# One kernel, one core: the slot loop of the mixture FFN written out, 23 slots in a row

## The chip, the cores and the metric

The kernel runs on one core of a Trainium2 chip. A core has five engines, each with its own stream of instructions: PE (matrix multiply, with PEld as the row of its weight loads), DVE (vector), ACT (scalar, activation functions), POOL (general work, here above all indirect DMAs) and SP (which only issues DMAs and waits). They are kept in step by semaphores: an instruction waits until a counter has reached a value, and others raise it when they end. The program is written engine by engine; no scheduler reorders it.

The metric is the device time of one execution in microseconds. The kernel before took 529.15 us in the median of three runs (528.42 to 531.01). Its profile is one more execution, of 528.83 us.

## The reference

Eight sequences of 256 tokens with 128 numbers each go through attention a, the FFN, attention b and the same FFN once more. Each adds to x what it computes from the normalised x:

```python
x = x + _L0_attn_a_ref(_layernorm(x), ...)
x = x + _L0_ffn_ref(_layernorm(x), ...)
x = x + _L0_attn_b_ref(_layernorm(x), ...)
x = x + _L0_ffn_ref(_layernorm(x), ...)

def _L0_ffn_ref(x, w_gate, b_gate, W1, b1, W2, b2):
    logits = x_flat @ w_gate + b_gate            # 2048 tokens, 8 experts
    probs = softmax(logits)
    route_p = max(probs); route_idx = argmax(probs)
    h = relu(x_flat @ W1[e] + b1[e])             # 128 -> 512, for every expert e
    y = h @ W2[e] + b2[e]                        # 512 -> 128
    return y[route_idx, token] * route_p
```

All data are float32. Which expert a token goes to is known only when the kernel runs.

## The kernel before

The kernel computes the FFN for the chosen expert of each token alone. While the tokens are normalised, POOL scatters their rows to DRAM (`rows`), each expert's tokens into a region of its own. Then the rows are worked off in **slots** of 128 rows, each slot belonging to one expert. 2048 tokens make 16 full tiles, and each of 8 experts may leave a last tile partly filled, so there are 16 + 8 - 1 = 23 slots, always. DVE writes two small tables: `expert`, the expert number of each slot, and `row`, where its rows begin.

Five engines work on a slot, three slots at a time in different phases. This is the part that the change touches, `ffn_tiles` on each engine with its function `step(s, ...)`:

- SP reads `row` and loads the slot's rows, 128 x 129 numbers, into `xg` (L384, L386). It has a loop of its own, two slots per turn, which waits until the buffer before last has been copied out.
- ACT copies the expert's first weights into one of two `W1s` buffers (L940), two slots ahead, and turns half of the hidden layer into `hT` (L952).
- PE, in step s: transposes the rows of slot s+1 into a PSUM bank (L1392), does the first matmuls of slot s (L1402, four of them), then the second matmuls of slot s-1 (L1412, four). There is one bank for the transpose, so the next transpose waits until DVE has copied the last one out.
- DVE, in step s: marks the token numbers of slot s+1 (`token`, L668), copies its transposed rows into `xgT` (L670), does the other half of `hT` of slot s (L675), then adds b2 to the result of slot s-1 and so writes `yo` (L684). There are two `yo` buffers; before writing one DVE waits for the scatter out of it two slots earlier.
- POOL scatters `yo` by the token numbers to DRAM (`slots`, L1130).

Every instruction whose weights or biases depend on the expert needs the expert number in a register of its engine. A `value_load` reads it from the table: a TENSOR_LOAD, some register work and a check that the number is in range. PE and ACT read what they need in every step (L1384, L939, L948). DVE needs two numbers in step s, that of slot s for b1 and that of slot s-1 for b2. The one it has read for slot s (L664) it gives back as `held`, and the next step uses it as the number of the slot before; only where `held` is None does it read that one too (L662).

The helper `slot_steps` (L323) calls `step` for an engine. The steps -1 to 2 and 21 to 23 are written out. Between them stands a loop of three turns with six steps each (L330). Six is a multiple of two, so the buffers' parity is known in the text; the slot's number is not, so the counts that semaphores are waited for and the places in the tables are computed in registers in each step. `held` cannot go around the loop's end: it is None at the head of a turn and behind the loop. All engines but SP use this helper, and both FFN stages do.

Of the kernel before, what the change touches and what calls it, by code (L numbers as in the profile page):

```python
# [34 lines left out]
SLOTS = NT + NE - 1  # L35
# [4 lines left out]
TURN = 6  # L40
# [34 lines left out]
def build(nc, x_in, Mq_in, Mk_in, Mv_in, wq_in, wdown_in, wkup_in, wvup_in, wo_in,  # L75
          wg_in, bg_in, W1_in, b1_in, W2_in, b2_in, cst_in, sel_in, out, xs_dram):
    with ExitStack() as ctx:
# [244 lines left out]

        def slot_steps(eng, step, last):  # L323


            held = None
            for s in range(-1, 3):
                held = step(s, s % TURN, held)
            each = TURN
            with eng.Fori(0, (SLOTS - 5) // each) as k:  # L330
                held = None
                for i in range(each):
                    held = step(k * each + (3 + i), (3 + i) % TURN, held)
            held = None
            for s in range(SLOTS - 2, last + 1):
                held = step(s, s % TURN, held)

        x_view = x_in.rearrange("b (u p) d -> p (b u) d", p=P)
        out_view = out.rearrange("b (u p) d -> p (b u) d", p=P)
# [81 lines left out]
        def _(dve):  # L421
# [233 lines left out]
            def ffn_tiles(n):  # L655
# [3 lines left out]
                def step(s, turn_at, held):  # L659
# [26 lines left out]
                    return e  # L686

                slot_steps(dve, step, SLOTS)

            def ffn_add(n, c):  # L690
# [177 lines left out]
        def _(act):  # L868
# [63 lines left out]
            def ffn_tiles(n):  # L932

                f = ffn[n]

                act.wait_ge(f["table"], 1)

                def weights(s, par):
                    e = act.value_load(expert[0:1, bass.ds(s, 1)], min_val=0, max_val=NE - 1)  # L939
                    act.copy(W1s[:, par, :], W1[:, bass.ds(e, 1), :].squeeze(1)).then_inc(f["w"], 1)  # L940

                weights(0, 0)
                weights(1, 1)

                def step(s, turn_at, held):
                    par = turn_at % 2
                    if live(s):
                        e = act.value_load(expert[0:1, bass.ds(s, 1)], min_val=0, max_val=NE - 1)  # L948
                        act.wait_ge(f["h"], s + 1)
                        waits(act, f["y"], s - 1)  # L950
                        for c in range(MC // 2):
                            last = act.activation(hT[:, par, c, :], hidden(par, c), ACT.Relu,  # L952
                                                  bias=b1[:, bass.ds(e, 1), c:c + 1].squeeze(1))
                        last.then_inc(f["hTa"], 1)
                    if live(s) and live(s + 2):
                        weights(s + 2, par)

                slot_steps(act, step, SLOTS - 1)
# [84 lines left out]
        def _(pool):  # L1043
# [78 lines left out]
            def ffn_tiles(n):  # L1122

                f = ffn[n]

                def step(s, turn_at, held):
                    if live(s):
                        pool.wait_ge(f["yo"], s + 1)
                        pool.sem_inc(f["go"], 1)
                        pool.indirect_dma_start(out=y_dram, out_offset=bass.IndirectOffsetOnAxis(token[:, turn_at, :], 0),  # L1130
                                                in_=yo[:, turn_at % 2, :], in_offset=None
                                                ).then_inc(f[f"out{turn_at % 2}"], 16)

                slot_steps(pool, step, SLOTS - 1)
# [567 lines left out]
```

## Time and profile before

| | before |
|---|---|
| runs, median (lowest to highest) | 529.15 us (528.42 to 531.01) |
| the profiled execution | 528.83 us |
| its span, first to last instruction | 527.0 us |
| instructions | 15113 |
| PE busy | 400.9 us (76%) |
| DVE busy | 322.4 us (61%) |
| ACT busy | 241.4 us (46%) |
| POOL busy | 217.0 us (41%) |
| slots of the first FFN, about | 182 to 227 us |
| slots of the second FFN, about | 467 to 511 us |

The span is what the rows below are counted in; 1.8 us of the execution lie around it. Busy time counts an engine's work on data. Reads of registers, branches, waits and the issuing of DMAs are not busy time: an engine can be late although its busy share is small, because its stream of instructions is taken up by these. In the chain of waits such pieces carry a q (DVEq). "issue" is time in which an engine waited for nothing that the profile shows.

### The profile page before, as it was taken

To read this page: it belongs to the slowest core of one execution; us is meant where nothing else is said; L and a number is where in the kernel's file an instruction comes from. 1 tells how busy PE (TensorE), PEld (TensorE's weight loads), DVE (VectorE), ACT (ScalarE), POOL (GpSimd) and SP (SyncE) were. 2 spreads that over 40 slices of the span, in tenths; PEclk is the share of its full clock that TensorE was granted. 3 is DMA by queue.
4 is the path that set the end of the run, shared out by engine and by line. 5 is a ranking of instruction groups with operands and counts; after the bars stand their busy time and mean duration, and the time that the engine had idled before them with its cause. 6 is when DMAs were issued, how large, how long until landed. Compare 5 with 4: busy or idle time off the path is not lost.

```text
span 527.0 us, 15113 instructions
## 1 busy us (share of the span) xinstructions
PE 400.9 (76%) x4962; PEld 319.2 (61%) x4963; DVE 322.4 (61%) x1153; ACT 241.4 (46%) x575; POOL 217.0 (41%) x313
## 2 busy tenths in 40 slices
PE   2858879999863699946466899899898876299990
PEld 1736667788652589933135567667666664188990
DVE  2554567888856345527864676685777656545553
ACT  1464663666520355511134666567557440145540
POOL 4042334555554244432566056246351344224441
PEclk9987999999775599985577999999999997589996
DMA  8999800000000122221000000000000000012215
GB/s 249 273 219 296 267 2 8 8 10 10 11 22 20 26 62 60 60 76 31 0 1 2 1 1 2 1 0 0 0 1 3 12 26 27 26 42 61 60 54 169
DMA packets 43297, 29.04 MB, mean 55 GB/s; under 512 B 7184, under 2 KB 39312, under 8 KB 43120
## 3 DMA queue, kind: packets, MB, share of 16 engines
q1 hardware_dynamic: 37488, 21.69, 14.7%
q0 software_dynamic: 2496, 5.13, 2.8%
q10 hardware_dynamic: 3264, 1.57, 1.0%
q8 instruction: 29, 0.48, 0.4%
q14 instruction: 20, 0.16, 0.1%
HBM read 13.23 MB, written 15.16 MB: 54 GB/s over the span
## 4 chain that ended last, share of the span: by engine, by line
PE 54%; DVE 17%; issue 8%; DMA 8%; ACT 6%; POOL 3%; DVEq 2%; SPq 1%; POOLq 0%; ACTq 0%
PE bank L1274 6%; PE S L1402 6%; PE S L1315 5%; PE bank L1412 4%; DMA slots<-yo,token 3%; PE S L1488 3%; PE bank L1441 3%; ACT E L990 3%; PE bank L1291 3%; PE S L1489 3%; PE bank L1501 2%; PE bank L1464 2%; PE bank L1301 2%; PE bank L1433 2%; PE bank L1234 2%
## 5 line engine op out<-in xcount | busy, mean ns | idle before, releaser
L897 ACT ACTIVATE E<-S,nmax 128x256 f32<-128x256 f32 x128 | 59.2, 479 | 50.0 <-DVE nmax L529 50.0
L1130 POOL DMA_INDIRECT slots<-yo,token x46 | 44.0, 958 | 73.9 <-DVE yo L684 72.5
L1087 POOL TENSOR_TENSOR vs<-Va,rden 128x512 f32<-128x512 f32 x32 | 33.2, 1039 | 68.1 <-DVE rden L566 49.9
L990 ACT ACTIVATE E<-S 128x1536 f32<-128x1536 f32 x32 | 46.4, 1451 | 25.4 <-PE S L1492 25.4
L1402 PE MATMUL S<-xgT,W1s 128*128 128x128 f32 x368 | 54.5, 294 | 1.6 <-DVE xgT L670 1.3
L744 DVE TENSOR_REDUCE nm<-bank 128x2 f32<-128x512 f32 x64 | 41.2, 686 | 16.2 <-PE bank L1464 16.2
L1402 PEld LDWEIGHTS S<-xgT,W1s 128*128 128x128 f32 x368 | 47.8, 203 | 4.7 <-issue 2.6
L952 ACT ACTIVATE hT<-S,b 128x128 f32<-128x128 f32 x92 | 28.9, 364 | 45.8 <-PE S L1402 45.7
L1412 PE MATMUL bank<-W,hT 128*128 x368 | 49.7, 279 | 0.2
L529 DVE TENSOR_REDUCE nmax<-S 128x4 f32<-128x1024 f32 x32 | 39.0, 1219 | 16.1 <-PE S L1315 15.5
L1412 PEld LDWEIGHTS bank<-W,hT 128*128 128x128 f32 x368 | 45.6, 195 | 0.5 <-issue 0.5
L1315 PE MATMUL S<-QT,keys 64*128 64x256 f32 x256 | 39.8, 432 | 0.7 <-DVE Va L416 0.5
L1228 PE MATMUL bank<-cst,xnb 128*128 128x128 f32 x44 | 12.3, 378 | 36.5 <-DVE xnb L450 26.2
L1488 PE MATMUL S<-QT,keys 128*128 128x256 bf16 x128 | 35.8, 279 | 0.3
L940 ACT COPY W1s<-W 128x512 f32 x46 | 28.4, 618 | 15.8 <-issue 7.9
L1489 PE MATMUL S<-mT,sel 128*128 128x256 bf16 x128 | 35.6, 278 | 0.0
L668 DVE TENSOR_TENSOR token<-xg,pad 128x1 uint32<-128x1 f32 x46 | 7.4, 160 | 45.3 <-PE S L1402 23.5
L1228 PEld LDWEIGHTS bank<-cst,xnb 128*128 128x128 f32 x44 | 5.8, 180 | 42.0 <-DVE xnb L450 20.2
L675 DVE TENSOR_SCALAR hT<-S,b 128x128 f32<-128x128 f32 x92 | 27.8, 344 | 4.1 <-PE S L1402 4.1
L1065 POOL DMA_INDIRECT rows<-yg,pos x20 | 19.6, 980 | 22.0 <-DVE pos L489 16.8
L1491 PE MATMUL S<-QT,keys 128*128 128x128 bf16 x128 | 28.4, 222 | 0.0
L1492 PE MATMUL S<-mT,sel 128*128 128x128 bf16 x128 | 28.4, 222 | 0.0
(177 smaller groups left out, 978.2 us busy)
## 6 DMA issues: line engine op xcount, KB each, us to landing
rows<-zeros SPq DMA_DIRECT2D x1, 8768.0 KB, 33.9
xg<-rows SPq DMA_DIRECT2D x46, 64.5 KB
W<-in_L_ffn_W SPq DMA_DIRECT2D x1, 2048.0 KB, 10.1
x<-in_L_attn_a_x SPq DMA_DIRECT2D x4, 256.0 KB, 3.9
yg<-in_select SPq DMA_DIRECT2D x1, 1024.0 KB, 8.9
yg<-slots SPq DMA_DIRECT2D x8, 128.0 KB, 3.5
yg<-slots ACTq DMA_DIRECT2D x8, 128.0 KB, 3.9
slots<-yo,token POOLq DMA_INDIRECT x46
```

The source lines that it names most:

```text
L529: dve.tensor_reduce(nmax[:, hp, :], S4[:, 2 * (hp % 2):2 * (hp % 2) + 2, :] .rearrange("p h (c q) -> p h c q", c=2), AX.X, ALU.max, negate ...
L744: dve.tensor_reduce(nm[:, 1, h0:h0 + 2], pb[2 + d][:, :].rearrange("p (h k) -> p h k", h=2), AX.X, ALU.max, negate=True).then_inc(bs["max" ...
L897: last = act.activation(E[:, hp, h, c, :], S[hp % 2][:, h, c * T:(c + 1) * T], ACT.Exp, bias=nmax[:, hp, k:k + 1], accum_out=den[:, hp, k: ...
L990: act.activation(Eb[:, q % 2, :, :], S4[:, 0:3, :], ACT.Exp, scale=SCALE_B).then_inc(bs["exp"], 1)
L1087: pool.tensor_tensor(vs[:, q, :, :, :], v, r, ALU.mult).then_inc(a_vs, 1)
L1130: pool.indirect_dma_start(out=y_dram, out_offset=bass.IndirectOffsetOnAxis(token[:, turn_at, :], 0), in_=yo[:, turn_at % 2, :], in_offset=None
L1274: last = pe.matmul(dst[64 * h:64 * h + 64, j * P:(j + 1) * P], M[:, jq * KA:(jq + 1) * KA], xb[:, p, h * P:(h + 1) * P], start=True, stop= ...
L1315: last = pe.matmul(S[hp % 2][:, h, c * T:(c + 1) * T], KH[rows, p, hp, 4 * c:4 * c + 4, :], QT[rows, p, :, hp * RT:(hp + 1) * RT], start=T ...
L1402: last = pe.matmul(hidden(par, c), W1s[:, par, c * P:(c + 1) * P], xgT[:, par, :], start=True, stop=True)
L1412: last = pe.matmul(pb[2 - par][:, 0:D], hT[:, 1 - par, c, :], W2[:, bass.ds(e, 1), c, :].squeeze(1), start=(c == 0), stop=(c == MC - 1))
L1488: pe.matmul(dst, kT[:, p, n, h, 0:P], qT[:, p, n, :], start=True, stop=False)
L1489: pe.matmul(dst, sel[:, hh, :], mT[:, :, :], start=False, stop=True)
```

## The change

The loop is gone. All steps from -1 to the last are written out on PE, DVE, ACT and POOL, in both FFN stages, with the slot's number as a constant:

```diff
         def slot_steps(eng, step, last):
 
-
-            held = None
-            for s in range(-1, 3):
-                held = step(s, s % TURN, held)
-            each = TURN
-            with eng.Fori(0, (SLOTS - 5) // each) as k:
-                held = None
-                for i in range(each):
-                    held = step(k * each + (3 + i), (3 + i) % TURN, held)
-            held = None
-            for s in range(SLOTS - 2, last + 1):
-                held = step(s, s % TURN, held)
+            for s in range(-1, last + 1):
+                step(s, s % TURN, None)
```

The functions `step` are as they were. What a step gives back is not used any more, and each is called with None. SP's loop over the gathers does not go through this helper and stays. The lines below the helper are ten lower in the changed file: L684 becomes L674.

DVE, one step within a turn of the loop before. `xg`, `xgT`, `hT` and `yo` are the tiles named above, `S` is the PSUM of the hidden layer and `f0_` begins the semaphores of the first FFN:

```order
L664 REGISTER_ALU
L664 TENSOR_LOAD expert
L664 ISA x2
L666 REGISTER_ALU
L668 ISA [waits f0_h,f0_xt]
L668 TENSOR_TENSOR token<-xg,pad 128x1
L670 COPY xgT<-bank 128x128
L675 ISA [waits f0_y,f0_h]
L675 TENSOR_SCALAR hT<-S,b 128x128
```

The same step in the changed kernel:

```order
L652 TENSOR_LOAD expert
L652 ISA x2
L654 TENSOR_LOAD expert
L654 ISA x2
L658 TENSOR_TENSOR token<-xg,pad 128x1 [waits f0_h,f0_xt]
L660 COPY xgT<-bank 128x128
L665 ISA [waits f0_y,f0_h]
L665 TENSOR_SCALAR hT<-S,b 128x128
```

The register work for counts and places is gone (L664, L666, L668 before), and ahead of `token` there are two reads of the expert table in place of one. From `hT` on the step has the same instructions.

PE at the head of the loop before, up to the first of the second matmuls:

```order
L330 UNCONDITIONAL_BRANCH
L330 ISA
L1384 TENSOR_LOAD expert
L1384 ISA x2
L1390 ISA
L1392 MATMUL bank<-cst,xg 128x128 [waits f0_xgT,f0_in0]
L1402 MATMUL S<-xgT,W1s 128x128 [waits f0_hTa,f0_hTd,f0_xgT,f0_w]
L1402 MATMUL S<-xgT,W1s 128x128 x3
L1408 REGISTER_ALU
L270 REGISTER_ALU [waits f0_hTd,f0_hTa]
L1412 ISA [waits f0_yo]
L1412 MATMUL bank<-W,hT 128x128
```

The same place in the changed kernel:

```order
L1374 TENSOR_LOAD expert
L1374 ISA x2
L1382 MATMUL bank<-cst,xg 128x128 [waits f0_xgT,f0_in0]
L1392 MATMUL S<-xgT,W1s 128x128 [waits f0_hTa,f0_hTd,f0_xgT,f0_w]
L1392 MATMUL S<-xgT,W1s 128x128 x3
L1402 ISA [waits f0_yo,f0_hTd,f0_hTa]
L1402 MATMUL bank<-W,hT 128x128
```

The matmuls, their order and their waits are the same; the branch and the registers for the loop's counts are gone, and this text is repeated for each slot, where the loop's text was run three times.

## Rows read from the trace of the kernel before

**Rows 1.** Windows of both stages: us, busy of five engines, PEclk, DMA share, GB/s
```profile
182.00:227.00 45.00, 42.89 (x350) 40.46 (x350) 23.17 (x101) 24.67 (x60) 19.16 (x20) 0.99 0.19 56
467.00:511.00 44.00, 42.19 (x349) 40.09 (x348) 23.33 (x102) 25.01 (x61) 19.15 (x20) 1.00 0.20 59
```

**Rows 2.** Timeline of PE, first stage: start us, us busy, first matmuls of a step
```profile
184.50 1.06 PE L1402 MATMUL S<-xgT,W1s 128*128 128x128 f32 x8
187.16 1.13 PE L1402 MATMUL S<-xgT,W1s 128*128 128x128 f32 x8
...
193.47 1.06 PE L1402 MATMUL S<-xgT,W1s 128*128 128x128 f32 x8
196.05 1.13 PE L1402 MATMUL S<-xgT,W1s 128*128 128x128 f32 x8
198.58 1.13 PE L1402 MATMUL S<-xgT,W1s 128*128 128x128 f32 x8
201.01 1.13 PE L1402 MATMUL S<-xgT,W1s 128*128 128x128 f32 x8
...
211.26 1.13 PE L1402 MATMUL S<-xgT,W1s 128*128 128x128 f32 x8
214.01 1.13 PE L1402 MATMUL S<-xgT,W1s 128*128 128x128 f32 x8
...
224.08 1.13 PE L1402 MATMUL S<-xgT,W1s 128*128 128x128 f32 x8
226.25 1.13 PE L1402 MATMUL S<-xgT,W1s 128*128 128x128 f32 x8
```

**Rows 3.** Chain of waits, second stage, a return to the loop's head: start us, us
```profile
495.26 0.07 DVE yo L684
...
495.41 0.23 issue
...
495.77 0.39 DVEq L662
...
496.57 0.30 DVEq L664
...
497.54 0.28 DVE xgT L670
...
497.86 0.33 PE bank L1392
```

**Rows 4.** Timeline of DVE: out of the first loop, and second stage: start us, us
```profile
224.26 0.29 DVE L684 TENSOR_TENSOR yo<-bank,b 128x128 f32<-128x128 f32 x1
...
225.86 0.28 DVE L670 COPY xgT<-bank 128x128 f32<-128x128 f32 x1
...
500.24 0.29 DVE L684 TENSOR_TENSOR yo<-bank,b 128x128 f32<-128x128 f32 x1 [0.26 <-PE bank L1412]
```

**Rows 5.** Lines L662 and L330 on DVE: ns min/median/max, first and last start us
```profile
L662 DVEq TENSOR_LOAD <-expert x8: 308/322/391, 184.9 to 508.4; - x8
...
L330 DVEq ALU_OP  x6: 40/40/40, 198.2 to 508.3; - x6
L330 DVEq COMPARE_BRANCH  x6: 50/56/67, 198.3 to 508.3; - x6
```

**Rows 6.** Chain of waits, second stage, first turn of the loop
```profile
474.50 0.39 issue
```

**Rows 7.** DMA queue of PE's code: whole span, 170 to 230, 189 to 196 us
```profile
q8 instruction: 29, 0.48, 0.4%
...
q8 instruction: 2, 0.03, 0.2%
...
q8 instruction: 1, 0.02, 0.9%
```

**Rows 8.** Chain of waits, first stage: two scatters out of yo, issue to landing
```profile
190.41 3.85 DMA slots<-yo,token
...
208.26 2.58 DMA slots<-yo,token
```

## The prediction, on record before the changed kernel was run

> **What bounds the kernel now.** I read the windows of the two FFN slot stages first, then the timeline of PE in them, then the chain of waits, then the DMA queues. The change touches nothing outside these two stages, 182 to 227 us and 467 to 511 us, so I price it there. In them PE is busy for 42.89 of 45.00 us and for 42.19 of 44.00 us at 0.99 to 1.00 of its full clock [rows 1]. Whatever the change does, removing PE's idle time cannot give back more than 2.1 + 1.8 = 3.9 us, unless PE's own work gets shorter, and its matmuls stay as they are.
>
> The timeline of PE shows where the idle time lies. One step is one start of the line L1402 to the next. Within a turn of the loop the pace is 2.03 us (201.01 to 211.26 in five steps: 2.05; 214.01 to 224.08 in five: 2.01). Four steps of the first stage are longer: the one into the loop (184.50 to 187.16, 2.66 us), the two back to its head (198.58 to 201.01, 2.43; 211.26 to 214.01, 2.75) and the one out of it (224.08 to 226.25, 2.17) [rows 2]. The chain of waits at such a place, here the last return of the second stage, says who is late: DVE. From the issue of yo at 495.26 to the transpose at 497.86 pass 2.60 us: the loop's count and branch with a gap of 0.23 us behind them, then two reads of the expert number one after the other (L662, 0.80 us later L664), then token and xgT, for which PE waits [rows 3]. Elsewhere in the turn DVE makes one read, since the previous step hands its number on.
>
> **The change part by part.**
>
> (a) The loop goes. The four long steps hold 10.01 - 4 x 2.03 = 1.9 us beyond the pace. The second stage has the same four places, and PE idles nearly as long there [rows 1]; I count 2 x 1.9 = 3.8 us saved. This is nearly all of PE's idle time, so it is also the upper end. Below it lies zero, if what makes these steps long returns elsewhere.
>
> (b) It does return in part. The new helper passes None in every step, so DVE makes the second read (L662) in every step that has a previous slot, 22 in a stage, where it made it in 4 (8 in both stages [rows 5]). That work is not hidden by its engine being idle on average: it stands between yo, which waits for PE's second matmuls, and xgT, which PE's transpose of the step after next waits for. The path has two legs. From a transpose that waited (497.86) to the next yo but one, 500.24: 2.38 us [rows 3, 4]. From yo to the next transpose with two reads and no loop registers: the step out of the loop is already written like that. There yo starts at 224.26 and xgT ends at 225.86 + 0.28 = 226.14; a transpose starts 0.04 us later (the gap between xgT and the transpose at 497.86, read in the chain), and 0.15 us of it are the loop's last count and branch with their gaps [rows 3 to 5]. That leaves 226.18 - 224.26 - 0.15 = 1.77 us. Two steps of PE fit into 2.38 + 1.77 us, so DVE's path allows one step per 2.08 us, against 2.03 us now. The shorter registers (counts and addresses are constants) are in this price already. 20 steps in each stage at 0.05 us more: 40 x 0.05 = +2.0 us. The bounds: 0, if PE's pace of 2.03 us covers it, and 40 x 0.14 = 5.6 us, if every step became as long as the step out of the loop is now (2.17 us, with the loop's end in it).
>
> (c) DVE's code becomes longer. In its first pass over the loop's text DVE stood for 0.39 us at 474.50 with no wait open [rows 6]; in the later turns there is no such gap at the same instruction. I read this as the price of running into text for the first time, at one place in the eleven steps that were written down so far. With 23 steps written down there are two or three such places in a stage, say five in both. With one read per step DVE had some 0.3 us in hand and could hide the gap; by (b) it has nothing in hand now. So each costs between 0 and 0.39 us; I take 0.3, nearer to the upper end because DVE is the late one: 5 x 0.3 = +1.5 us.
>
> The Trainium skill ("Runtime: NRT & Kernel Launch", section "Instruction fetch mechanics") says that the sequencer streams code in blocks ahead of itself, so that crossing into the next is mostly hidden, that a taken branch breaks this, and that kernels therefore prefer full unrolling. The 0.23 us behind the branch agree with the second half of that; the 0.39 us of rows 6 do not look hidden. By the page the term (c) would be zero.
>
> (d) PE's longer text has to be fetched. Its code comes in packets of 16 KB on a queue of its own: 29 of them take 0.4% of 16 engines' span, 0.004 x 16 x 527.0 / 29 = 1.2 us each, on one DMA engine. The first stage holds two of them for the eleven written steps [rows 7]; 23 steps need about four, so two more in each stage. They share the DMA engines with the row transfers. The one place where this can be seen: between 189 and 196 us lies one code packet, and the scatter of yo that starts at 190.41 lands after 3.85 us, where another took 2.58 [rows 7, 8]. DVE's next yo into that buffer waits for it, and the steps 193.47 to 196.05 and 196.05 to 198.58 take 2.58 and 2.53 us, 1.05 us beyond the pace [rows 2]. A packet that meets no transfer costs nothing, so each of the four costs 0 to 1.05 us. The transfers of a slot occupy the DMA engines for a part of a step only and most packets are met by some slack; I take 0.3: 4 x 0.3 = +1.2 us.
>
> Parts at no cost: on ACT, the same two reads as before with constant addresses, between its copy of W1s and its wait for PE; POOL's and PE's loop registers, beside their waits. SP keeps its own loop over the gathers, so "on all engines" leaves it out, and the reads of the expert number stay everywhere, since it is data.
>
> The sum: -3.8 + 2.0 + 1.5 + 1.2 = +0.9 us on the profiled execution, 528.83 us (span 527.0, 1.8 us around it, which the change leaves alone): 529.7. The median of the runs is 0.3 us above that execution, so I forecast 530.0 us.
>
> **The rivals.**
>
> Fetching is hidden: (c) and (d) cost nothing, -3.8 + 2.0 = -1.8 us, 527.3. For it: straight text outside the slot stages runs without such gaps in the chain. Against it: rows 6 and 8. The rule of the Trainium skill named above leads to this time.
>
> The second read is hidden as well: DVE's path stays below PE's 2.03 us, -3.8 us, 525.3. For it: DVE is busy for only half of these stages [rows 1]. Against it: the two legs above come from written-out instructions and leave no room; a busy share says nothing of a sequencer that reads registers.
>
> Slower: code packets keep meeting the row transfers. The place is the scatter of yo and the gather of xg, which are waited for within two steps; the price 1.05 us for each of the four more packets, and 0.39 us for each of the five gaps: -3.8 + 2.0 + 1.95 + 4.2 = +4.35 us, 533.5. It decides from about 0.75 us per packet (4 x 0.75 + 1.5 + 2.0 - 3.8 = 2.7). For it: the one collision that the rows show cost that much. Against it: most code packets of a stage must then hit one.
>
> **How the numbers follow.** The forecast has 0.48, the hidden fetch 0.22, the hidden read 0.10, the collisions 0.20. A change within 0.5% (2.65 us) cannot be told from none here. Faster by more needs the hidden read, or the hidden fetch with some of it: 0.12. Slower by more is the collisions and the upper edge of the forecast: 0.23. The rest, 0.65, is no change. The forecast's own range, with 0 to 0.6 us per packet and 0.1 to 0.39 per gap, is 527.8 to 531.7. For 8 in 10 I leave out the hidden read and the upper half of the collisions: 526.5 to 533.0.
>
> **What would show it.** After, the steps of PE should be even, at 2.05 to 2.1 us, without the four long ones. PE's transposes should wait for xgT by a little in most steps, and the chain should run through DVE's two reads (the lines that are now L662 and L664) in most of them. L662's line should count 44 reads where it counted 8. DVE should show two or three gaps of 0.3 to 0.4 us per stage with no wait open. The code queue of PE should hold about 33 packets, and steps longer than 2.3 us should stand beside one of them. Wrong would be: a pace of 2.03 or below with PE never waiting for DVE (then b is wrong), or long steps where no code packet and no gap is near (then something else is late), or a difference outside the two stages.

## The result

The changed kernel is slower by 0.95%: 533.64 us (median of 17 runs) beside 527.98 us for the kernel before on the same chip, ratio 1.0095 with a 95% interval of 1.0069 to 1.0121. By the ratio that is 5.0 us; the two medians are 5.7 us apart. The likeliest case of the prediction was no measurable change at 530.0 us. What came is nearest to its slower rival (533.5 us). The median lies 0.6 us above the range; the ratio, taken of 527.98 us, gives 533.0, its upper edge. Here and below, runs that came out disturbed (over 1.5% above the fastest of their kernel) are left out of the ratios: one of the changed kernel, four of the twelve of e3_pe with its profiled one, and two of the kernel before beside the last series.

The profiled execution took 533.17 us (before 528.83). These lines of its page answer to [rows 7]; the last is the group of PE's transposes (busy, mean ns | idle before them and what ended most of it):

```profile
span 531.4 us, 14898 instructions
...
q8 instruction: 33, 0.54, 0.4%
q14 instruction: 26, 0.21, 0.2%
...
L1382 PE MATMUL bank<-cst,xg 128*128 128x128 f32 x46 | 14.5, 316 | 20.7 <-DMA xg<-rows 18.9
```

Every line below the helper now stands 10 lower: PE's transpose is L1382, its first matmuls L1392, its second L1402; DVE's two reads are L652 (the second read, new in most steps) and L654, token is L658, xgT L660, yo L674. PE's code came in 33 packets in place of 29.

The windows of the two stages, in the columns of [rows 1]:

```profile
182.00:227.00 45.00, 43.38 (x347) 40.06 (x346) 22.49 (x100) 24.24 (x59) 19.42 (x21) 1.00 0.21 59
467.00:511.00 44.00, 39.63 (x322) 36.96 (x322) 21.59 (x93) 23.56 (x57) 17.23 (x18) 1.00 0.20 57
```

The first stage is as full as it was; the second has 2.6 us less of PE's work in the same window (39.63 against 42.19), at the full clock. PE's timeline says where. First an ordinary pair of steps, then the three long places of the second stage (start us, busy us, [idle before <- who ended it]):

```profile
199.67 1.13 PE L1392 MATMUL S<-xgT,W1s 128*128 128x128 f32 x8
...
201.64 1.13 PE L1392 MATMUL S<-xgT,W1s 128*128 128x128 f32 x8
...
478.63 1.13 PE L1392 MATMUL S<-xgT,W1s 128*128 128x128 f32 x8
...
481.64 0.33 PE L1382 MATMUL bank<-cst,xg 128*128 128x128 f32 x1 [0.98 <-DMA xg<-rows]
481.84 1.13 PE L1392 MATMUL S<-xgT,W1s 128*128 128x128 f32 x8
...
492.33 1.13 PE L1392 MATMUL S<-xgT,W1s 128*128 128x128 f32 x8
...
495.95 0.33 PE L1382 MATMUL bank<-cst,xg 128*128 128x128 f32 x1 [1.59 <-DMA xg<-rows]
...
504.98 1.13 PE L1392 MATMUL S<-xgT,W1s 128*128 128x128 f32 x8
...
508.08 0.33 PE L1382 MATMUL bank<-cst,xg 128*128 128x128 f32 x1 [1.07 <-DMA xg<-rows]
```

The loop's long steps of [rows 2] are gone. Ordinary steps take 1.97 and about 2.28 us in turn, 2.14 us on average, and in three places of the second stage PE waits 1.0 to 1.6 us for a load of rows. The chain of waits shows both new prices (start us, us):

```profile
197.59 0.29 DVE yo L674
197.88 0.04 DVEq L652
...
198.24 0.30 DVEq L654
...
198.93 0.10 DVE token L658
...
458.99 1.73 DMA xg<-rows
...
492.13 3.77 DMA xg<-rows
...
518.03 0.03 issue
518.06 0.02 DVEq L270
518.08 0.40 issue
518.48 0.06 DVEq L674
```

From the start of yo to the start of token pass 1.34 us, with both reads between them. The load that PE waits for at 495.95 took 3.77 us from its issue to its landing, where one at the head of the second stage took 1.73. And at 518.08, behind the last slot's steps, DVE stands for 0.40 us with no wait open, as in [rows 6].

In each of the three long steps a packet of PE's code starts 0.9 to 1.3 us behind the step's first matmuls, at 479.52, 493.67 and 506.04 us. This is PE's code queue in the window 492.1 to 496 us, which holds the second of them:

```profile
q8 instruction: 1, 0.02, 1.5%
```

Counted over the 20 steps from slot 2 to slot 22 of each stage (starts of the first matmuls in PE's timeline), the two stages took 43.64 + 43.13 = 86.77 us before and 43.73 + 46.57 = 90.30 us after: +3.53 us of the 4.3 us between the two profiled executions. The rest lies outside these steps, where the two differ both ways: 2.9 us less ahead of the first stage's slot 2, 3.5 us more between the two counts. Over all the profiled executions of this case the stretch between the counts takes 240.7 to 244.4 us, whatever the change, so nothing is read from it here.

### The profile page after: what moved, and what is told of

It reads as the page before. It is cut to its first block, busy times and chain, and to the rows that moved or that the text cites. A ratio compares the mean times of both kernels' runs of the same rounds, so it can differ in the third digit from the quotient of the medians.

```text
span 531.4 us, 14898 instructions
## 1 busy us (share of the span) xinstructions
PE 401.5 (76%) x4962; PEld 318.7 (60%) x4962; DVE 321.7 (61%) x1152; ACT 241.2 (45%) x574; POOL 216.1 (41%) x313
## 4 chain that ended last, share of the span: by engine, by line
PE 52%; DVE 17%; DMA 9%; issue 8%; ACT 6%; POOL 3%; DVEq 2%; SPq 2%; ACTq 0%; POOLq 0%
PE S L1392 6%; PE bank L1264 6%; DMA xg<-rows 4%; PE bank L1402 4%; PE S L1305 4%; ACT E L980 3%; PE S L1478 3%; PE bank L1431 3%; PE S L1479 3%; PE bank L1491 2%; PE bank L1281 2%; PE bank L1454 2%; DMA slots<-yo,token 2%; DVE nmax L519 2%; PE bank L1423 2%
## 5 line engine op out<-in xcount | busy, mean ns | idle before, releaser
L1392 PE MATMUL S<-xgT,W1s 128*128 128x128 f32 x368 | 55.0, 296 | 1.3 <-DVE xgT L660 1.3
L1392 PEld LDWEIGHTS S<-xgT,W1s 128*128 128x128 f32 x368 | 48.2, 205 | 4.2 <-issue 1.8
L1402 PE MATMUL bank<-W,hT 128*128 x368 | 49.8, 279 | 1.1 <-issue 0.7
L1402 PEld LDWEIGHTS bank<-W,hT 128*128 128x128 f32 x368 | 45.9, 196 | 1.5 <-issue 1.5
L658 DVE TENSOR_TENSOR token<-xg,pad 128x1 uint32<-128x1 f32 x46 | 7.3, 159 | 53.1 <-PE S L1392 37.7
L1305 PE MATMUL S<-QT,keys 64*128 64x256 f32 x256 | 38.3, 420 | 0.7 <-DVE Va L406 0.5
L1382 PE MATMUL bank<-cst,xg 128*128 128x128 f32 x46 | 14.5, 316 | 20.7 <-DMA xg<-rows 18.9
## 6 DMA issues: line engine op xcount, KB each, us to landing
xg<-rows SPq DMA_DIRECT2D x46, 64.5 KB
```

The source lines that it names most:

```text
L1305: last = pe.matmul(S[hp % 2][:, h, c * T:(c + 1) * T], KH[rows, p, hp, 4 * c:4 * c + 4, :], QT[rows, p, :, hp * RT:(hp + 1) * RT], start=T ...
L1392: last = pe.matmul(hidden(par, c), W1s[:, par, c * P:(c + 1) * P], xgT[:, par, :], start=True, stop=True)
L1402: last = pe.matmul(pb[2 - par][:, 0:D], hT[:, 1 - par, c, :], W2[:, bass.ds(e, 1), c, :].squeeze(1), start=(c == 0), stop=(c == MC - 1))
```

## The experiments

Two theories were put on record. Theory R: the second read of the expert's number sets the pace of the ordinary steps. Theory P: packets of PE's longer code get in the way of the row transfers. The diffs of e1_held and e11_late are against the changed kernel, those of e2_reads, e3_pe, e4_rest and e8_dve against the kernel before, and that of e9_dvereads against e8_dve. "The old loop" stands for the helper's old body. Where a diff adds `loop=False`, the engine that passes True keeps the old loop. The table gives the ratio to the kernel before with its 95% interval and, from PE's timeline of the profiled execution, the median of the 40 steps from slot 2 on, those of 2.9 us or more, and their sum over both stages. For e3_pe no steps are given.

| run | ratio (95%) | median step | steps of 2.9 us or more | both stages |
|---|---|---|---|---|
| kernel before | 1 | 2.06 | none | 86.77 |
| changed kernel | 1.0095 (1.0069 to 1.0121) | 2.25 | 3.21, 3.82, 3.30 | 90.30 |
| e1_held | 0.9893 (0.9856 to 0.9931) | 1.90 | 3.11, 3.80, 3.50 | 82.49 |
| e2_reads | 1.0160 (1.0117 to 1.0202) | 2.44 | 3.66 | 95.66 |
| e3_pe | 0.9999 (0.9963 to 1.0035) | | | |
| e4_rest | 0.9855 (0.9815 to 0.9896) | 1.97 | 3.85, 3.10 | 82.07 |
| e8_dve | 0.9844 (0.9796 to 0.9893) | 1.94 | 2.99 | 79.74 |
| e9_dvereads | 1.0033 (1.0002 to 1.0064) | 2.19 | none | 87.07 |
| e11_late | 1.0026 (0.9994 to 1.0058) | 1.96 | 3.38, 3.46, 4.22, 3.49, 3.64, 2.99 | 88.87 |
| e6_loop3 | 0.9982 (0.9946 to 1.0017) | 2.04 | 3.07, 2.90 | 86.61 |
| e7_flat3 | 1.0010 (0.9974 to 1.0045) | 2.17 | 3.04 | 87.27 |
| e5_rest3 | 0.9832 (0.9788 to 0.9876) | 1.97 | none | 79.69 |
| e10_dve3 | 0.9861 (0.9826 to 0.9896) | 1.96 | 3.03 | 79.96 |
| e12_held3 | 0.9883 (0.9850 to 0.9916) | 1.90 | 3.14, 2.99, 3.20 | 81.48 |

**The read alone: e1_held, e2_reads.** e1_held stays written out and hands the number on:

```diff
-            for s in range(-1, last + 1):
-                step(s, s % TURN, None)
+            held = None
+            for s in range(-1, last + 1):
+                held = step(s, s % TURN, held)
```

> All four engines stay written out, as in the changed kernel, but VectorE hands the expert's number on from step to step (as within a turn of the old loop) and so reads each number once. The changed kernel stands at 533.2 us in its profile, 5.0 above the kernel before. Theory R (the second read sets the pace of the ordinary steps: they came every 2.13 us on average in stage 1 of the changed kernel against 2.03 before, over 40 steps 4 us): the pace goes back to about 2.03, and the time falls by about 4 us, to 529 (0.2% over the kernel before); the three long steps of the second stage stay. Theory P (packets of TensorE's longer code, in the way of the row transfers, hold the whole loss): the ordinary pace stays near 2.1 and the time near 533.

e2_reads does the opposite: the old loop stays, and every step reads both.

```diff
                 for i in range(each):
-                    held = step(k * each + (3 + i), (3 + i) % TURN, held)
+                    step(k * each + (3 + i), (3 + i) % TURN, None)
```

(the steps outside the loop likewise)

> The loop over turns of six stays on all engines, as before the change; only VectorE reads both expert numbers anew in each step. No code grows but VectorE's, by five reads in a turn. Theory R: the ordinary step goes from 2.03 to 2.13 us and the time rises by about 3 to 4 us, to 531.5 (0.7% over the kernel before). Theory P: no change within 0.2%, 528.

Measured: 0.9893 and 1.0160. Theory R has the direction both times, and only about four tenths of the size: e1_held is 10.7 us below the changed kernel (1.0095 - 0.9893 = 0.0202 of 528 us) where 4 were expected, e2_reads 8.5 us above the kernel before where 3 to 4 were. The reason is in e1_held's chain of waits, which in such a stretch runs through PE alone:

```profile
196.09 0.11 PE bank L1383
196.19 0.89 PE S L1393 x8
197.09 0.89 PE bank L1403 x8
197.98 0.11 PE bank L1383
198.09 0.89 PE S L1393 x8
198.98 0.89 PE bank L1403 x8
```

A step is 0.11 + 0.89 + 0.89 = 1.90 us there: PE works without a pause. I had taken the loop's 2.03 us for PE's own pace. The window 200 to 218 us, in columns of [rows 1], before and then e1_held:

```profile
200.00:218.00 18.00, 17.28 (x143) 16.25 (x142) 9.96 (x44) 10.49 (x26) 7.71 (x9) 1.00 0.20 59
```

```profile
200.00:218.00 18.00, 17.98 (x158) 17.63 (x158) 11.13 (x46) 11.54 (x28) 8.79 (x10) 1.00 0.24 69
```

The busy time rises by 4% (17.28 to 17.98 us), the matmuls done in it by 10% (143 to 158), at the same clock. In this profile a group of eight matmuls counts 1.06 to 1.13 us as busy, where e1_held starts the next group 0.89 us later. The modelled lengths reach over the small waits behind them, so the idle time of PE was no measure of what could be won.

What DVE does between yo and token, start to start, in each kind of step (its timeline; before, changed kernel, e2_reads and e8_dve in this order):

```profile
203.18 0.29 DVE L684 TENSOR_TENSOR yo<-bank,b 128x128 f32<-128x128 f32 x1 [0.18 <-PE bank L1412]
204.16 0.16 DVE L668 TENSOR_TENSOR token<-xg,pad 128x1 uint32<-128x1 f32 x1 [0.69 <-issue]
```

```profile
197.59 0.29 DVE L674 TENSOR_TENSOR yo<-bank,b 128x128 f32<-128x128 f32 x1
198.93 0.16 DVE L658 TENSOR_TENSOR token<-xg,pad 128x1 uint32<-128x1 f32 x1 [1.05 <-PE S L1392]
```

```profile
204.39 0.29 DVE L680 TENSOR_TENSOR yo<-bank,b 128x128 f32<-128x128 f32 x1
205.99 0.16 DVE L664 TENSOR_TENSOR token<-xg,pad 128x1 uint32<-128x1 f32 x1 [1.31 <-PE S L1398]
```

```profile
197.46 0.29 DVE L688 TENSOR_TENSOR yo<-bank,b 128x128 f32<-128x128 f32 x1 [0.26 <-PE bank L1416]
198.19 0.16 DVE L672 TENSOR_TENSOR token<-xg,pad 128x1 uint32<-128x1 f32 x1 [0.44 <-issue]
```

Loop and one read: 0.98 us. Written out and two reads: 1.34. Loop and two: 1.60. Written out and one: 0.73. The medians over the 40 such legs of each kernel are 0.98, 1.34, 1.58 and 0.73. So a read costs 0.6 us on this leg, and the loop's register work 0.25 us. Note that the releaser named for the token, PE's matmuls S, is not what it waited for with two reads: DVE was reading registers. The change takes 0.25 us off the leg and puts 0.6 us on. By the prediction's two legs, which are shared by two steps, 0.6 us on one leg is 0.3 us a step; from e8_dve to e9_dvereads below the median step rises by 0.25 us.

**Which engine's text: e3_pe, e4_rest, e8_dve.** All three hand the number on.

```diff
-        def slot_steps(eng, step, last):
+        def slot_steps(eng, step, last, loop=False):
+            if not loop:
+                held = None
+                for s in range(-1, last + 1):
+                    held = step(s, s % TURN, held)
+                return
...
-                slot_steps(pe, step, SLOTS)
+                slot_steps(pe, step, SLOTS, True)
```

(behind the return the old loop stays as it was; this is e4_rest; in e3_pe the calls of DVE, ACT and POOL pass True in place of PE's, in e8_dve those of ACT, POOL and PE)

> Only TensorE's steps are written out; VectorE, ScalarE and GpSimd keep the loop of turns, with VectorE handing the number on. Theory P: the packets of TensorE's code (16 KB each, 33 of them instead of 29 in the changed kernel) meet the loads of rows as in the changed kernel, three loads of the second stage take 3.2 to 3.8 us instead of 1.7 and their steps 3.2 to 3.8 us instead of 2.1: +4 us, 532 (0.8% over the kernel before), more if the four long steps per stage at VectorE's returns to the loop's head stay. Theory R: no loss, as the second read is not there: 528 within 0.3%.

> VectorE, ScalarE and GpSimd are written out, with VectorE handing the number on and reading each once; TensorE keeps the loop of turns. Theory P: TensorE's code stays at 29 packets, no long loads beyond those of the kernel before; VectorE's long steps at the loop's returns are gone (-3.8 us), its gaps in code are +0.4 us each, about two per stage (+1.5): 526 (0.4% under the kernel before). Theory R: the same, since the second read is gone; a rival G (gaps at blocks of code and the small packets of 8 KB cost as much as the returns): 528 or above. If TensorE's own returns to its loop's head set the long steps, they stay, and so does 528.

> VectorE alone is written out, handing the number on; TensorE, ScalarE and GpSimd keep the loop; two buffers. In e1_held and e4_rest the ordinary step is 1.90 to 1.97 us against 1.97 to 2.03 in the loop. Theory V (VectorE's instructions set the step: constants in place of registers and no returns to the head): the whole gain of e4_rest is here, ratio 0.985. Rival A (ScalarE's or GpSimd's loop holds part of it): ratio 0.99 to 0.995.

Measured: 0.9999, 0.9855, 0.9844. The queue q8 is PE's: it has 33 packets in e3_pe and 29 in e4_rest. e8_dve holds the whole gain: writing out VectorE alone is enough, 1.6% below the kernel before; it is the lowest of the three, though no different from e4_rest by the intervals. e4_rest was expected at 526 us and came at 521.4, for the reason just shown. Theory P missed in e3_pe, where it had 532 us: PE's long text shows no cost in the ratio while DVE's loop sets the pace. A smaller cost is not excluded: the median of all twelve runs is 531.36 us, 2.0 us over the kernel before. Beside e4_rest, in the same series, it costs e1_held 0.4% (2.0 us; the intervals overlap). Their step sums differ by 0.4 us only, so this stays a weak result.

**The read without PE's text, and the read in another place: e9_dvereads, e11_late.** e9_dvereads is e8_dve with

```diff
-                    held = step(s, s % TURN, held)
+                    step(s, s % TURN, None)
```

> VectorE alone is written out, as in e8_dve (ratio 0.9844), but reads both numbers in each step, as in the changed kernel; TensorE, ScalarE and GpSimd keep the loop, so TensorE's code is as short as in the kernel before. Theory R (the second read costs the ordinary step 0.2 us or more by itself: 2.13 us against 1.92): 44 x 0.21 = 9 us over e8_dve, ratio 1.0015. With theory P beside it, the long steps of the changed kernel's second stage are not there, so this is below the changed kernel (1.0095) by about 4 us. Rival: the read only costs where TensorE's long code is there too (the two wait on the same memory): ratio 0.985.

Measured: 1.0033, 10.0 us above e8_dve (0.0189 of 528.7) and 3.3 us below the changed kernel. The read has its price by itself, and the text of the three other engines adds about 3.3 us to it. In the second stage PE waits for loads 3.8 us in the changed kernel and never in e9_dvereads (waits of PE in that stage: us, times, longest; first the changed kernel, then the only line of e9_dvereads):

```profile
PE bank L1382 <- DMA xg<-rows: 3.8, 4, 1.6
```

```profile
PE bank L1395 <- DVE xgT L673: 0.5, 1, 0.5
```

e11_late moves the read within the step:

```diff
-                    if live(s - 1) and before is None:
-                        before = dve.value_load(expert[0:1, bass.ds(s - 1, 1)], min_val=0, max_val=NE - 1)
                     if live(s):
                         e = dve.value_load(expert[0:1, bass.ds(s, 1)], min_val=0, max_val=NE - 1)
...
                     if live(s - 1):
+                        before = dve.value_load(expert[0:1, bass.ds(s - 1, 1)], min_val=0, max_val=NE - 1)
                         dve.wait_ge(f["y"], s)
```

> The changed kernel with the second read of the expert's number moved within VectorE's step: no longer ahead of the token and xgT, but behind hT, ahead of the wait for TensorE's second matmuls. The number of instructions is the same. Theory R by place (the read costs because it stands between yo and xgT, where nothing covers it; behind hT VectorE's sequencer runs ahead of its engine): VectorE's two legs shrink by about 0.3 us a step of the 0.64 us that the read takes, the pace goes from 2.13 to 1.95 to 2.03 and the ratio from 1.0095 to about 1.000 (0.996 to 1.004). Theory R by sum (a read costs the same wherever it stands): ratio 1.0095. The long steps of the second stage stay in either.

Measured: 1.0026, as theory R by place had it. There are as many reads as in the changed kernel, only later in the step, and the median step falls from 2.25 to 1.96 us. Its timeline of DVE:

```profile
197.25 0.29 DVE L673 TENSOR_TENSOR yo<-bank,b 128x128 f32<-128x128 f32 x1 [0.36 <-PE bank L1401]
197.97 0.16 DVE L656 TENSOR_TENSOR token<-xg,pad 128x1 uint32<-128x1 f32 x1 [0.43 <-PE S L1391]
```

yo to token is 0.72 us again; the read now runs in front of yo, beside hT and the wait for PE. What e11_late does not reach is e1_held's time. Its long steps, expected to stay as they were, became more: it has six steps of 2.99 to 4.22 us, at five of which a packet of PE's code starts within 1.8 us of the step's start.

**A third buffer for the rows: e6_loop3, e7_flat3, e5_rest3, e10_dve3, e12_held3.** If theory P is right in full, a load that starts a step earlier has slack for the packet.

```diff
-        xg = sb("xg", [P, 2, W])
+        xg = sb("xg", [P, 3, W])
...
-                    waits(sp, f["xgT"], s - 1)
+                    waits(sp, f["xgT"], s - 2)
...
-                load(0, 0)
-                load(1, 1)
-                with sp.Fori(1, SLOTS // 2) as k:
-                    load(k * 2, 0)
-                    load(k * 2 + 1, 1)
-                load(SLOTS - 1, 0)
+                for i in range(3):
+                    load(i, i)
+                with sp.Fori(1, SLOTS // 3) as k:
+                    for i in range(3):
+                        load(k * 3 + i, i)
+                for i in range(SLOTS % 3):
+                    load(SLOTS - SLOTS % 3 + i, i)
```

(and the waits and addresses of PE and DVE for three buffers; e6_loop3 is the kernel before with it, e7_flat3 the changed kernel, e5_rest3 e4_rest, e10_dve3 e8_dve, e12_held3 e1_held)

> The kernel before (all engines in the loop of turns) with three buffers for the gathered rows, as a control for e5_rest3 and e7_flat3. In the profile of the kernel before PE waited for a load in its stages for 14.4 us, nearly all of it at the start of the two stages; the long steps of 2.5 to 2.75 us were VectorE's returns to the loop's head. Theory P: little to gain, one or two steps, 0 to 1 us: ratio 0.998 to 1.0. If loads without slack held back the ordinary steps of the loop too (2.03 us), those fall to 1.9 and the ratio is 0.99.

> The changed kernel (all engines written out, VectorE reading both numbers in each step) with three buffers for the gathered rows. The changed kernel stood at 1.0095, with steps of 3.21, 3.82 and 3.30 us in its second stage and one of 2.61 us in its first, against 2.13 for the ordinary one. Theory P: these become ordinary, 1.1 + 1.7 + 1.2 + 0.5 = 4.5 us less: ratio 1.001; the ordinary pace of 2.13 us stays, as it is the second read's. Theory that the long steps are VectorE's own gaps in code: they stay, ratio 1.0095.

> As e4_rest (VectorE, ScalarE and GpSimd written out, VectorE handing the number on, TensorE looped), with three buffers for the gathered rows in place of two, so that a load starts one step earlier (SyncE's loop then makes three loads a turn). e4_rest stood at 0.9855 of the kernel before, about 521.4 us, and its profile has steps of 3.85, 3.10, 2.38 and 2.38 us among steps of 1.90 to 2.0. Theory P (packets of TensorE's code hold up loads that have no slack): these steps become ordinary, which is 1.9 + 1.15 + 0.4 + 0.4 = 3.9 us less: 517.5 us, ratio 0.978. Rival Q (the delay sits elsewhere in the step, in the scatter or in a queue that a third buffer doesn't change): no change, ratio 0.985.

> e8_dve with three buffers for the gathered rows. e8_dve stood at 0.9844; its profile has one step of 2.99 us in the first stage and steps of 2.1 to 2.3 us where the others have 1.90. Theory P: the step of 2.99 becomes ordinary, 1 us less: ratio 0.9825. If nothing but TensorE's own work is left, ratio 0.984.

> All four engines written out, VectorE handing the number on (e1_held, ratio 0.9893, second stage with steps of 3.11, 3.80 and 3.50 us among steps of 1.90), with three buffers for the gathered rows. Theory P: the three long steps become ordinary, 1.2 + 1.9 + 1.6 = 4.7 us less, and 0.6 for the step of 2.54 in the first stage: ratio 0.979. If the long steps come from elsewhere: 0.989.

Measured: 0.9982, 1.0010, 0.9832, 0.9861, 0.9883. The control gains nothing, and the changed kernel falls by 0.85%, 4.5 us, as theory P had it; two of its three long steps are gone, one of 3.04 us is left, and the sum falls by 3.0 us. In the two others theory P missed. e10_dve3 gains nothing on e8_dve, and its long step stays (3.03 us). e5_rest3 loses its long steps, and 2.4 us from the sum, but its time falls at best by 0.2% from e4_rest (0.9832, where theory P had 0.978 and its rival 0.985). e12_held3 missed: 0.9883 where 0.979 was expected, no different from e1_held, and it has three long steps still. Its chain names what is late now (start us, us):

```profile
471.89 4.21 DMA slots<-yo,token
...
483.73 0.30 DVE yo L677
...
484.81 3.83 DMA slots<-yo,token
...
488.85 0.29 DVE yo L677
...
495.63 4.04 DMA slots<-yo,token
```

At all three long steps it is the scatter of yo, which has two buffers still: 4.21, 3.83 and 4.04 us, where an undisturbed scatter of the kernel before took 2.58 [rows 8]. It is the collision of rows 8 once more. In e1_held the chain ran through such a scatter at the first of its three (4.27 us), and through loads of rows at the other two; there the wait has moved. A third buffer for yo as well was not tried.

That a code packet is what delays the load can be seen in e1_held, at its second long step of the second stage. The load in the chain, and then the DMA queues in four stretches, from 485.8 to 486.7, to 487.7, to 488.45 and to 489.0 us (packets, MB, share of 16 engines):

```profile
485.02 3.98 DMA xg<-rows
...
489.04 0.33 PE bank L1383
```

```profile
q1 hardware_dynamic: 135, 0.06, 28.9%
...
q8 instruction: 1, 0.02, 6.5%
...
q1 hardware_dynamic: 144, 0.07, 36.8%
...
q1 hardware_dynamic: 9, 0.00, 3.0%
```

A load has 144 packets (432 on q1 for the three loads issued between 484 and 491 us), nine for each of 16 engines. By 486.7 us 135 of them have started, the share of fifteen engines. In the next microsecond no load moves and PE's code does, one packet of 16 KB for 6.5% of 16 engines' microsecond, which is one engine for 1.04 us. The nine that were missing start behind it: the last two stretches hold them and the 144 packets of the next load (which of them are whose, the rows don't say). The landings of the scatter that is under way say the same: of its sixteen, fifteen have come by 487.12 us and the last at 489.19. So a load is as late as its last engine, and the code packet occupies one. Why the landing comes 1.2 us after the code packet's end (it starts at 486.77) is open.

## Why the prediction missed

The sum was +0.9 us, and +5.0 us came. What failed are the sizes of two terms, the second read (b) and the packets of PE's code (d), and the bound of 3.9 us set ahead of them. By its own steps, with the terms in the order of the sum:

(a) The loop's long steps, -3.8 us: they are gone. All eight steps over 2.45 us before (four a stage, 2.53 to 2.75 us) hold 4.7 us above the ordinary one of 2.05. Five of them are steps into the loop or back to its head, with 3.2 us. The other three, with 1.5 us, follow a packet of PE's code (192.04 and 479.41 us), as in the collision of [rows 8]; I had not counted these here.

(b) The second read, +2.0 us: the mechanism and the place were right, the size was not. 2.08 us a step was forecast, 2.14 measured (mean of the 35 steps below 2.45 us, against 2.05 of the 32 such steps before): 40 x 0.09 = +3.5 us, between the bounds of 0 and 5.6. The forecast of even steps was wrong, they alternate; and L652 made 46 reads, not 44, as the step behind the last slot has one too. The deeper fault is that the term was a net of two large ones. DVE's shorter registers, which I had "in this price already", let the step fall to near PE's own 1.90 us as long as the read is not added: writing out DVE alone is worth 8.2 us (e8_dve), and the read takes 10.0 us back (e9_dvereads). The sentence that no more than 3.9 us could be won from PE's idle time is refuted by e8_dve.

(c) and (d) Code gaps and code packets, +2.7 us together: right in kind, too small in size. The packets became 33, as counted, and three of them made steps of 3.2 to 3.8 us: 3.21 + 3.82 + 3.30 - 3 x 2.14 = 3.9 us, with the steps of 2.46 and 2.61 us 4.7 us. Beside the 1.5 us of such steps before, that is 3.2 us more for four more packets, 0.8 us each where 0.3 was taken. Of the gaps of (c) the first stage shows two in the open, 0.42 us at 185.09 and 0.39 us at 218.22, and the one at 518.08 stands behind the last slot. The first in the chain:

```profile
185.09 0.42 issue
```

These two places are 256 VectorE instructions apart, and e9_dvereads, which has the same VectorE text, has gaps of 0.42 and 0.39 us at the same two instructions. So a gap belongs to a place in the text, as (c) had it; there were fewer in the open than the five counted. The failed choice is the 0.3 us per packet, "most packets are met by some slack". In the second stage each of three packets cost 1.1 to 1.7 us, above the upper bound of 1.05, which came from one collision with the scatter; here it is the load of rows, named in the rival, that came late. The sum by the traces is then -4.7 + 3.5 + 4.7 = +3.5 us in the steps, and the time is up by 5.0 us; the other 1.5 us are not assigned. In e9_dvereads, with the code of the three other engines as short as before, 3.3 us of it are gone; how much of (c) is in the rest is not separated.

The rivals. The hidden fetch (527.3 us) fell, with gaps of 0.39 to 0.42 us on VectorE and a load of 3.77 us beside a code packet. The Trainium skill ("Runtime: NRT & Kernel Launch", section "Instruction fetch mechanics") has a crossing mostly hidden and has kernels prefer full unrolling where possible. On the first the trace disagrees, by the numbers just named. On the second the runs agree in part: all four engines written out with the number handed on are faster than the loop (e1_held, 0.9893), but one engine written out and three in their loops is as fast or faster (e8_dve, 0.9844; the intervals overlap). The hidden second read fell with e1_held. The slower rival had the place right, the load of xg and the scatter of yo, and a price per packet that was still too low for three of them, while packets of the first stage cost 0.5 us or nothing.

What stays open: why some packets hit hard and others not at all. In the changed kernel and e1_held the long steps are in the second stage (e1_held: 3.11, 3.80, 3.50 us against 2.54 at most in the first), in e4_rest the longest is in the first (3.85 us). Open too is why the scatter holds up e12_held3 so much and e7_flat3, which gains from the third buffer, so little. A slower step leaves the scatter more time before its buffer is wanted, which would fit, but no run shows it by itself.

## What to carry over

Price a loop's removal by what the sequencer does between two instructions on the late engine, start to start, and by kind of step; a read of a register from memory (0.6 us here) belongs where its engine waits anyway, and a value that the last step had is handed on. Write out the engine that is late and leave the others in their loops: in these runs their text bought nothing, and its code has to be fetched over the DMA engines that carry the data. To see what an engine could still give, count its instructions in a window, not its busy time.

## What the runs showed of the hardware

A busy PE hid a tenth of its pace: 17.28 of 18.00 us busy with 143 matmuls, and 17.98 with 158, at the same granted clock. One packet of code, about 1 us on one of 16 DMA engines, made a 64.5 KB load of rows last 3.98 us, because a sixteenth of the load came behind it. VectorE stood for about 0.4 us with no wait open at fixed places of its text (0.42 and 0.39 us, 256 instructions apart). And a third buffer for the load left the wait at the next transfer with two buffers (3.83 to 4.21 us for the scatter) at the faster pace, while it gave 4.5 us at the slower one.
